# Operands of causal attention and of product keys loaded one stage earlier, and a ring of four score banks in layer 3's cross attention

**Profile.** How to read it: one execution, slowest core, us unless ns; L and a number is a source line. 1 busy time by engine, 2 the same in 40 slices (tenths; PEclk the granted TensorE clock), 3 DMA queues, 4 the chain that set the end, 5 groups by cost and what they waited for, 6 DMA issues and landing times. The chain is left out here.

```text
span 3062.3 us, 57839 instructions
## 1 busy us (share of the span) xinstructions
PE 2585.5 (84%) x23817; PEld 2245.4 (73%) x23842; DVE 2054.4 (67%) x5600; ACT 1090.5 (36%) x2088; POOL 327.6 (11%) x310
## 2 busy tenths in 40 slices
PE   5997977999679699999999999967854688866994
PEld 4786866999668589899999989956742344456994
DVE  4334666777566598887888888765656566536774
ACT  2321533666335131222223222203313155533663
POOL 0002002444120000000000000010000000003552
PEclk8998987999889799999999999989988599978997
DMA  2000004555300300000000000010003100014664
GB/s 68 1 1 20 1 18 149 211 201 202 129 20 1 145 2 2 2 2 2 2 2 2 2 2 2 2 58 1 1 7 106 44 33 33 18 34 143 208 218 147
DMA packets 59680, 171.40 MB, mean 56 GB/s; under 512 B 14489, under 2 KB 40346, under 8 KB 53018
## 3 DMA queue, kind: packets, MB, share of 16 engines
q0 software_dynamic: 15456, 110.90, 10.4%
q1 hardware_dynamic: 43962, 56.80, 5.6%
HBM read 141.20 MB, written 26.21 MB: 55 GB/s over the span
## 5 line engine op out<-in xcount | busy, mean ns | idle before, releaser
L1657 PE MATMUL ps<-ex_xT,ex_parts 128*115 128x256 f32 (+1 forms) x2760 | 355.4, 285 | 19.4 <-DVE ex_parts L1745 16.0
L1657 PEld LDWEIGHTS ps<-ex_xT,ex_parts 128*115 128x115 f32 (+1 forms) x2760 | 338.1, 185 | 24.0 <-issue 19.9
L1919 PE MATMUL ps<-pk_valueT,pk_hot 128*64 128x32 f32 x8192 | 309.2, 263 | 0.7 <-ACT pk_valueT L2004 0.7
L1919 PEld LDWEIGHTS ps<-pk_valueT,pk_hot 128*64 128x64 f32 x8192 | 306.6, 154 | 2.7 <-ACT pk_valueT L2004 0.9
L1892 PE MATMUL ps<-pk_xT,pk_down 128*128 128x128 f32 x2048 | 254.0, 278 | 0.0
L2621 DVE TENSOR_REDUCE ah_partial<-ps 128x8 f32<-128x1024 f32 (+2 forms) x192 | 178.3, 954 | 95.5 <-PE ps L2495 93.0
L1892 PEld LDWEIGHTS ps<-pk_xT,pk_down 128*128 128x128 f32 x2048 | 239.0, 192 | 1.3 <-issue 0.5
L1929 PE MATMUL ps<-pk_up,pk_hidden 128*128 128x256 f32 x1024 | 223.8, 379 | 1.6 <-DVE pk_hidden L2116 1.6
L1929 PEld LDWEIGHTS ps<-pk_up,pk_hidden 128*128 128x128 f32 x1024 | 194.4, 190 | 34.2 <-issue 6.7
L1990 ACT ACTIVATE pk_hidden<-ps 128x512 f32<-128x512 f32 x128 | 77.1, 603 | 374.3 <-PE ps L1892 374.3
L1745 DVE TENSOR_TENSOR ex_parts<-mx_raw,ex_parts 128x690 fp32r<-128x690 f32 (+4 forms) x253 | 203.9, 852 | 4.7 <-ACT ex_parts L1700 3.8
(11 more groups left out here) (379 smaller groups left out, 4425.9 us busy)
## 6 DMA issues: line engine op xcount, KB each, us to landing
ex_results<-result SPq DMA_DIRECT2D x32, 256.0 KB, 3.0
q_parts<-ph_qkT SPq DMA_DIRECT2D x12, 512.0 KB, 4.1
ah_q<-q_parts SPq DMA_DIRECT2D x32, 192.0 KB
normal<-rt_rows SPq DMA_DIRECT2D x2, 2048.0 KB, 7.5
pk_down<-in_L_ffn_down SPq DMA_DIRECT2D x1, 4096.0 KB, 17.9
pk_up<-in_L_ffn_up SPq DMA_DIRECT2D x1, 4096.0 KB
ah_k<-k_parts SPq DMA_DIRECT2D x16, 192.0 KB
g_x<-in_x SPq DMA_DIRECT2D x1, 2048.0 KB
```

Source lines behind the costliest of these rows:

```text
L1657: last = nc.tensor.matmul(ps[0:R, bank, j * SLOTS:(j + 1) * SLOTS], parts[:, b % 2, left, w:w + R], xT[:, b % 2, right, k, :], start=(k + ...
L1919: last = nc.tensor.matmul(ps[half * KEYS:(half + 1) * KEYS, W + n % WBUF, i * HALF:(i + 1) * HALF], hot[:, n % RING, i, :], valueT[:, half ...
```

**Old kernel.**

- median of 3 runs: 3092.43 us (3085.84 to 3094.76)
- profiled execution, its own time: 3064.11 us
- span of its profile: 3062.3 us
- PE busy: 2585.5 us (84%)
- DVE busy: 2054.4 us (67%)
- ACT busy: 1090.5 us (36%)
- stretches of the change: product keys from about 1012 us; layer 3's cross attention to 2278 us; projection of heads 2279 to 2366 us; causal attention from 2367 us, its first matmul on heads at 2387.9 us and its first scores at 2426.1 us

**Computes.**

```python
x = x + tanh(g_xattn[2]) * L2_xattn(layernorm(x), ctx)      # 16 heads, 77 keys
x = x + tanh(g_ffn[2]) * L2_ffn(layernorm(x))               # product keys
x = x + tanh(g_xattn[3]) * L3_xattn(layernorm(x), ctx)      # 16 heads, 77 keys
x = x + tanh(g_ffn[3]) * L3_ffn(layernorm(x))               # causal attention, then experts

def L2_ffn(x):
    q = (rmsnorm(x, norm_w) @ wq).reshape(B, T, 8, 2, 128)
    sim = einsum('bthpd,hkpd->pbthk', q, keys)               # top 16 of each side, experts by pairs
    ...

def L3_xattn(x, context):
    q = layernorm(x, gamma, beta) @ w_q
    k, v = split(context @ w_kv)
    out = softmax(q * scale @ k.T) @ v                       # per head
    return (out @ w_out + b_out) * tanh(gate)

def L3_ffn(x):
    qkv = rmsnorm(x, ln1_w) @ wqkv.T                         # 16 heads, 4 groups of keys, 16 wide
    q, k = rope(q), rope(k)
    x = x + causal_softmax(q @ k.T) @ v @ wo.T
    ...                                                      # two of eight experts
```

**Patch.** Layer 3's cross attention: scores go bank by bank through a ring of four PSUM banks, turned probabilities through two, and x has a bank of its own; TensorE runs one tile ahead where it ran two. ScalarE copies all turned probabilities of a tile before the next exponential.

```diff
-        SC, PT, OUT = 0, 6, 7
+        SC, SCBUF, PT, OUT, XB = 0, 4, 4, 6, 7
...
+        def score_bank(n, j):
+            _, h0, heads = HEAD_BANKS[j]
+            return slice(h0, h0 + heads), ps[:, SC + (3 * n + j) % SCBUF, 0:heads * NKEY]
+
+        def turned_bank(n, k):
+            return PT + (3 * n + k) % 2
...
             def turn_x(n):
-                if 0 < n <= 3:
+                if n:
                     pe.wait_ge(xT_ready, n)
-                if n > 3:
-                    pe.wait_ge(tile_done, n - 3)
...
+            def scores(n, j):
...
+                if fill >= SCBUF:
+                    pe.wait_ge(centred, fill - SCBUF + 1)
...
             def turn_probs(n, k):
                 first, chunks = PT_FILLS[k]
-                if 3 * n + k:
-                    pe.wait_ge(pT_ready, 3 * n + k)
+                if 3 * n + k >= 2:
+                    pe.wait_ge(pT_ready, 3 * n + k - 1)
...
             def attend(n):
                 pe.wait_ge(pT_ready, 3 * n + 3)
-                pe.wait_ge(xT_ready, min(n + 4, TILES))
                 if n:
                     pe.wait_ge(tile_done, n)
...
             turn_x(0)
             pe.wait_ge(constants, 4)
-            for n in range(2):
-                for bank in range(3):
-                    scores(n, bank)
-                turn_x(n + 1)
+            for j in range(3):
+                scores(0, j)
+            turn_x(1)
             for n in range(TILES):
+                if n + 1 < TILES:
+                    scores(n + 1, 0)
+                    scores(n + 1, 1)
                 pe.wait_ge(probs_ready, n + 1)
-                for k in range(3):
-                    turn_probs(n, k)
-                    if n + 2 < TILES:
-                        scores(n + 2, k)
-                    if k == 0 and n + 3 < TILES:
-                        turn_x(n + 3)
+                turn_probs(n, 0)
+                if n + 1 < TILES:
+                    scores(n + 1, 2)
+                if n + 2 < TILES:
+                    turn_x(n + 2)
+                turn_probs(n, 1)
+                turn_probs(n, 2)
                 attend(n)
...
             def exponent(n):
-                act.wait_ge(centred, n + 1)
+                act.wait_ge(centred, 3 * n + 3)
...
             act.wait_ge(constants, 4)
             high_x(0)
             high_x(1)
-            high_x(2)
             exponent(0)
             for n in range(TILES):
                 turned_probs(n, 0)
-                if n + 3 < TILES:
-                    high_x(n + 3)
+                if n + 2 < TILES:
+                    high_x(n + 2)
+                turned_probs(n, 1)
+                turned_probs(n, 2)
                 if n + 1 < TILES:
                     exponent(n + 1)
-                turned_probs(n, 1)
-                turned_probs(n, 2)
...
             def centre(n):
-                dve.wait_ge(scores_ready, n + 1)
-                for heads, bank in score_banks(n):
-                    last = nc.vector.tensor_reduce(row_max[:, heads].rearrange("p (b h) -> p b h", b=bank.shape[1]), bank, AX_X, ALU.max)
-                s.link(last)
+                row_maxima(n, 0)
+                row_maxima(n, 1)
                 if n >= 2:
                     dve.wait_ge(pT_psum_ready, 3 * (n - 1))
-                for heads, bank in score_banks(n):
-                    wide = row_max[:, heads].rearrange("p (b h) -> p b h", b=bank.shape[1]).unsqueeze(3).broadcast_to(bank.shape)
-                    last = nc.vector.tensor_tensor(probs[:, n % 2, heads, :].rearrange("p (b h) k -> p b h k", b=bank.shape[1]), bank, wide,
-                                                   ALU.subtract)
-                last.then_inc(centred, 1)
+                subtract(n, 0)
+                subtract(n, 1)
+                row_maxima(n, 2)
+                subtract(n, 2)
...
             low_x(0)
+            centre(0)
             low_x(1)
-            centre(0)
-            low_x(2)
             normalise(0)
             for n in range(TILES):
                 if n:
                     add_up(n - 1)
                 if n + 1 < TILES:
                     centre(n + 1)
-                if n + 3 < TILES:
-                    low_x(n + 3)
+                if n + 2 < TILES:
+                    low_x(n + 2)
                 if n + 1 < TILES:
                     normalise(n + 1)
             add_up(TILES - 1)
```

```diff
+def heads_attention(nc, g, dram, layer, load_next=None):
...
+            if load_next is not None:
+                load_next(sp)
...
         @block.sync
         def _(sp):
-            sp.dma_start(wqT, dram["L2_ffn_wqT"]).then_inc(keys_loaded, 16)
-            sp.dma_start(keysT, dram["L2_ffn_keysT"]).then_inc(keys_loaded, 16)
             sp.dma_start(gain[:], dram["L2_ffn_norm"]).then_inc(gain_loaded, 16)
...
+def layer_2(nc, g, dram):
+
+    with ExitStack() as ctx:
+        st = Stage(nc, ctx, "l2")
+        valueT = st.sb("valueT", [P, 64, P])
+        keys_loaded = st.sem("keys_loaded")
+        wqT, keysT = product_key_views(valueT)
+
+        def load_keys(sp):
+            sp.dma_start(wqT, dram["L2_ffn_wqT"]).then_inc(keys_loaded, 16)
+            sp.dma_start(keysT, dram["L2_ffn_keysT"]).then_inc(keys_loaded, 16)
+
+        heads_attention(nc, g, dram, 2, load_keys)
+        product_key_experts(nc, g, dram, valueT, keys_loaded)
```

```diff
+        q, k = st.sb("q", [P, HEAD_BUFS, MEMBERS // 2, S], F32R), st.sb("k", [P, HEAD_BUFS, S], F32R)
+        loaded = [st.sem(f"loaded{n}") for n in range(HEAD_BUFS)]
+        project_heads(nc, g, dram, inner, values, q, k, loaded)
+        attend_heads(nc, g, dram, values, attended, q, k, loaded)
...
+def load_heads(sp, g, q, k, loaded, n):
+
+    for s in range(2):
+        rows = slice(64 * s, 64 * s + PARTS * HEAD)
+        sp.dma_start(k[rows, n % HEAD_BUFS, :].bitcast(F32), g.k_parts[:, n * HEAD:(n + 1) * HEAD, :]).then_inc(loaded[n % HEAD_BUFS], 16)
+        for p in range(MEMBERS // 2):
+            h = MEMBERS * n + 2 * p + s
+            sp.dma_start(q[rows, n % HEAD_BUFS, p, :].bitcast(F32), g.q_parts[:, h * HEAD:(h + 1) * HEAD, :])\
+                .then_inc(loaded[n % HEAD_BUFS], 16)
...
+                if group == 1:
+                    sp.wait_ge(upper_set, HEAD_BUFS)
+                    sp.wait_ge(lower_set, HEAD_BUFS)
+                    for n in range(2):
+                        sp.wait_ge(stored[n], 16 * STORES)
+                    for n in range(HEAD_BUFS):
+                        load_heads(sp, g, q, k, loaded_heads, n)
             for slot in range(2):
                 sp.wait_ge(stored[slot], 16 * STORES * (NG // 2))
+            for n in range(HEAD_BUFS):
+                sp.wait_ge(loaded_heads[n], 16 * (MEMBERS + 2))
...
+            pool.wait_ge(ones_ready, 2)
+            for n in range(HEAD_BUFS):
+                nc.gpsimd.memset(k[32:64, n].bitcast(F32), 1.0).then_inc(upper_set, 1)
+            pool.wait_ge(upper_set, HEAD_BUFS)
             norm.gpsimd(pool)
             norm2.gpsimd(pool)
...
-            act.wait_ge(loaded, 64)
-            for t in range(TILES):
+            def turned_x(t):
                 act.wait_ge(xT_psum_ready, t + 1)
                 if t >= 2:
                     act.wait_ge(qkv_psum_ready, t - 1)
@@ -2310,6 +2352,12 @@
                     last = nc.scalar.activation(xT[:, t % 2, c, :], ps[:, XT + t % 2, c * P:(c + 1) * P], ACT.Copy,
                                                 scale=gain[:, c:c + 1])
                 last.then_inc(xT_ready, 1)
+
+            act.wait_ge(loaded, 64)
+            turned_x(0)
+            for t in range(TILES):
+                if t + 1 < TILES:
+                    turned_x(t + 1)
                 act.wait_ge(qkv_psum_ready, t + 1)
...
             norm2.vector(dve, inner, xn, "rms", xn_ready)
+            dve.wait_ge(upper_set, HEAD_BUFS)
+            for n in range(HEAD_BUFS):
+                nc.vector.memset(k[96:128, n].bitcast(F32), 1.0).then_inc(lower_set, 1)
             dve.wait_ge(loaded, 64)
             dve.wait_ge(ones_ready, 2)
...
             def load(n):
-                if n >= BUFS:
-                    sp.wait_ge(scores_ready, M_PER * (n - BUFS + 1))
-                for s in range(2):
-                    rows = slice(64 * s, 64 * s + MAX_ROWS)
-                    sp.dma_start(k[rows, n % BUFS, :].bitcast(F32), g.k_parts[:, n * HEAD:(n + 1) * HEAD, :]).then_inc(loaded[n % BUFS], 16)
-                    for p in range(PAIRS):
-                        h = MEMBERS * n + 2 * p + s
-                        sp.dma_start(q[rows, n % BUFS, p, :].bitcast(F32), g.q_parts[:, h * HEAD:(h + 1) * HEAD, :])\
-                            .then_inc(loaded[n % BUFS], 16)
+                sp.wait_ge(scores_ready, M_PER * (n - BUFS + 1))
+                load_heads(sp, g, q, k, loaded, n)
...
-            for n in range(BUFS):
-                sp.wait_ge(upper_set, n + 1)
-                sp.wait_ge(lower_set, n + 1)
-                if n:
```

(114 more changed lines are left out.)

20 lines of the change are left out of this document (4 added, 16 removed).

**Forecast.** The prediction took the kernel as one serial line of stages, each change costed by when its stage lets the next step begin. Product keys -8, cross attention -3 and heads +6 gave -5 us: 3087 us, range 3072 to 3101.

**Effect.** The kernel now needs 1.0% less time.

The kernel took 3050.21 us, median of 4 runs (3041.27 to 3056.82), where the kernel before took 3089.14 us (3071.39 to 3094.76, 4 runs). The two medians lie 38.9 us apart. The ratio, by which whole kernels are compared here, is 0.990, with a 95% interval of 0.9867 to 0.9933: faster by about 31 us, or 21 to 41 by the interval. The forecast was 3087 us, with a range from 3072 to 3101.

What follows compares the result with a forecast made beforehand.

Steps and rivals of the forecast that it cites:

- The cross attention, forecast at -3 us: Layer 3's cross attention: two banks of turned probabilities remove TensorE's 26.5 us wait for ScalarE over 16 tiles; -3 us.
- 10.6 us against 10.8: Cross attention's time for one tile, after against before; the product with the values still waits for ScalarE's last copy.
- come back as a wait of the product with the values: Cross attention: that product must wait for ScalarE's last copy, standing behind the two ACTIVATEs of the next x; -3 us remained.
- Product keys, forecast at -8 us: Product keys: keys there a stage early end VectorE's 8.3 us of waiting for the first product; -8 us.
- Heads, forecast at +6 us: Projection and causal attention: three early loads delay first products, less ScalarE's new order and shorter waits of lowest maxima; +6 us.
- let loads and stores share the engines from the start: Projection's end: stores of groups 2 and 3 share three engines with loads of about 46 us, adding some 12 us.
- 119 (2398 less 2278.9): Causal attention: first products come near 2398 us on the trace instead of 2387.9, behind all three loads.
- Forecast -5 us: Whole kernel: -8 for product keys, -3 for cross attention and +6 for heads make -5 us, 3087 us.
- The case slower than forecast: Stores wait fully behind the loads and cross attention's chain grows 0.5 us a tile: 3104 us; chance of slower 0.10.

**Why the prediction was wrong.**

The main cause of the gain is layer 3's cross attention. Changed alone in the kernel before, it took the time from 3080.63 to 3045.13 us (ratio 0.9904, interval 0.9872 to 0.9936), as much as the whole change (0.990); its stage fell from 260.2 to 238.8 us.

- **The cross attention, forecast at -3 us, gave 22.3.** This is the step that failed. The forecast priced the steady tile alone, as 10.6 us against 10.8 with sixteen tiles, and nothing for how the stage opens and ends. The tile came to 10.31 us against 10.82, which gives 6.6 us over thirteen tiles. The opening, up to the first tile's addition to x, fell from 95.6 to 85.6 us, and the rest of the stage, behind the fourteenth tile's addition, from 23.9 to 18.3. So 15.6 of the 22.3 us lie where the pipeline fills and drains. The long opening and end stood in the trace of before, in the stage's first and last tiles and not in a tile of its middle.
- **Why fill and drain were long.** With two tiles ahead, all scores of the second and of the third tile stood in TensorE's program before the first product with the values. In the opening TensorE also idled 6.7 us for the first probabilities, and the first six score matmuls of the third tile behind that took 2.66 us, where six took 1.50 in the middle of the stage; the granted clock of the 22 us around it (2093 to 2115) was 0.77, between the levels of 1.2 and 2.4 GHz, and 1.00 after the change. At the end two tiles had no scores left to fill TensorE's waits, and their products took 6.41 and 6.27 us against 4.48; after the change the last took 4.59. The Trainium skill's "TensorE: Matmul & The Clock Gate" (What's actually happening) says that the default state is throttled and activity releases the throttle; the rows of opening and end agree with it.
- **The queue or the late centring.** With the first tile centred earlier in the kernel before, and nothing else changed, a single run still opened in 95.3 us, but at a lower clock. Beside another profile of the old order at that clock (29.5 us from first scores to first addition, against 32.8) the earlier centring is worth about 3 us. Beside the kernel with one tile ahead and one bank of turned probabilities, which had its first probabilities ready at nearly the same moment (79.0 us, against 79.8) and its first tile through 7.6 us sooner (87.7 against 95.3), most of the rest is the work queued ahead. How the 10.0 us between the two profiles' openings divide between less queued work, earlier centring and the clock was not separated further: the old order's own opening took 95.6 us in one profile and 100.2 in another.
- **The second bank.** Before, TensorE waited 26.5 us in all for ScalarE to empty the one bank of turned probabilities. The forecast said that this would come back as a wait of the product with the values, by its -3 us all but 3 of it; 16.0 us did. The forecast does not say how its 10.6 us add up. The trace shows an overlap that a plain sum misses: ScalarE's two ACTIVATEs of the next x (0.81 us) and the three copies behind them (0.59, 0.28 and 0.28) make 1.96 us added up and took about 1.6, since a copy begins before what stands ahead of it has ended. With one bank and all else changed the stage took 250.5 us, so one tile ahead is worth 9.7 us and the second bank 12.6 on top, give or take the clock of the openings.
- **Product keys, forecast at -8 us, gave 10.0.** The mechanism was right: with the weights there, VectorE's 8.3 us of waiting for the first product are gone. The other 2 us lie later, between the first and the last tile's addition to x (879.2 us before, 877.3 after), where the code is unchanged; their cause is open.
- **Heads, forecast at +6 us, cost 11.0.** The cost of the early loads was seen rightly, but not how the stores meet them. The forecast let loads and stores share the engines from the start; the stores of groups 2 and 3 were issued only once all eighteen loads were, 33 us after the first of them, because the loads ahead of them held the issuing engine (one issue grew from 0.7 to 2.3 us and more). The first products came 121.9 us after the projection's start where the forecast had 119 (2398 less 2278.9), and before 109.1; the first scores came 156.2 us after it, against 147.3. Another 2 us were lost behind them, in unchanged code, at a granted clock of 0.96 against 0.97. With the loads put back and ScalarE's new order in the projection kept, first scores came after 135.8 us and the ratio to before was 0.9833: the early loads alone cost 20 us, the new order alone gives 11.5. The loads run on about 3 of the 16 engines however early they are issued (share 0.19 at 77 to 78 GB/s in both kernels). By the Trainium skill's "DMA: Bandwidth & Descriptors" (Why a DMA increments its semaphore by 16 and not by 1), a copy issued like these uses as many engines as the largest number up to 16 that divides the slowest dimension of both sides; here these are 3 parts and 48 partitions, so 3. The trace agrees, with 0.19 against 3/16 = 0.1875.
- **The sum.** Forecast -5 us, measured 22.8 us between the two profiles and about 31 (21 to 41) by the ratio, so the profiles' 22.8 lie within it. Both profiled executions were quicker than their kernel's median (3064.11 against 3089.14 us, 3041.27 against 3050.21). The case slower than forecast had been named as one where the stores wait fully behind the loads; they came near that, issued only once all loads were, and the kernel was faster all the same, because the gain came from another part.

**What to carry to other kernels.**

Price a software pipeline in three parts, opening, steady tile and end, each from its own stretch of the trace: with sixteen tiles, 10.0 + 5.6 us came from the ends and 6.6 from the middle. Look at the clock of each stretch too, as the same opening took 95.6 and 100.2 us in two profiles. A shorter lookahead (how many tiles TensorE's scores run ahead) is a gain where the order still hides the latencies; here it also freed the banks that made the tile shorter. A load moved into an earlier stage becomes part of what that stage's end waits for, so move only what is needed first and can run beside the rest: one head group early put the first scores 26.3 us ahead of three groups early, though the whole kernel was then no faster than with none early (3029.66 and 3022.52 us).

**What the runs showed of the hardware that had not been expected.**

Causal attention's granted clock differs from run to run with the same code. The window from the first scores to the stage's end, of the kernel before and of the kernel with the cross attention alone changed:

```profile
2426.00:2698.00 272.00, 233.40 (x2368) 121.74 (x2389) 164.86 (x213) 151.90 (x183) 0.00 (x0) 0.97 0.07 24
```

```profile
2405.00:2695.00 290.00, 252.36 (x2368) 130.39 (x2389) 165.02 (x213) 152.21 (x183) 0.00 (x0) 0.89 0.06 22
```

Both have 2,368 matmuls in the window, at 0.97 and 0.89 of full clock, and 18 us lie between them. That is nearly as much as the effect under study, so stages were compared by their own lengths and not by the spans.

The issue of a DMA is not always short. With the three head groups loaded early, the first seven loads took 0.7 to 1.0 us each to issue, and those behind them 2.3 to 2.9 us, while the earlier ones still ran on about three engines; what stands behind them in program order is issued that much later. With one head group early the slow issues came behind the seventh transfer as well (2.80 us), now among the stores. What limits them, a number of transfers or of bytes, was not tested.
